# A mixture-of-experts stage that places its tokens three tiles at a time and scatters rows group by group

### What does this kernel compute?

```python
def _L0_ffn_ref(x, router_w, router_b, w1, w3, w2):      # E = 4 experts, K = 2 chosen, F = 1024
    xf = x.reshape(T, d)
    logits = xf @ router_w + router_b
    probs = jax.nn.softmax(logits, axis=-1)
    top_p, top_i = jax.lax.top_k(probs, K)
    top_p = top_p / jnp.sum(top_p, axis=-1, keepdims=True)
    gates = jnp.zeros((T, e), xf.dtype).at[jnp.arange(T)[:, None], top_i].add(top_p)
    h = jax.nn.silu(jnp.einsum('td,edf->etf', xf, w1)) * jnp.einsum('td,edf->etf', xf, w3)
    expert_out = jnp.einsum('etf,efd->etd', h, w2)
    return jnp.einsum('te,etd->td', gates, expert_out).reshape(b, s, d)
...
h = h + _L0_ffn_ref(_layernorm(h, axis=-1), L0_ffn_router_w, L0_ffn_router_b, L0_ffn_w1, L0_ffn_w3, L0_ffn_w2)
```

### What was edited?

The tokens' slots no longer depend on the total counts. Each expert has a region of its own in XS (17 blocks, so that XS has 68 blocks and not 36), and a token's row there is the count of earlier tokens of that expert, which TensorE sums with matmuls that go back over all earlier tiles (`rank`). `choose` and `place` work on one group of three tiles, and GpSimd scatters a group as soon as its slots are there. ScalarE's rounding and VectorE's splitting of the weights are put between the groups. A table gives each block its expert and its first row, which SyncE reads into a register ahead of each load; YS keeps the packed order, and SLOTI is formed for it at the end. The tokenizer zeroes 68 blocks. The softmax over four experts becomes one exponential of the difference of the two chosen logits.

```diff
-            with sp.Fori(0, NBLK) as j:
+            with sp.Fori(0, ROWS // BS) as j:
                 sp.dma_start(XS[bass.ds(j * BS, BS), :].rearrange("(c p) d -> p c d", p=P), ZERO[:]).then_inc(rows_zero, 16)
-            sp.wait_ge(rows_zero, 16 * NBLK)
+            sp.wait_ge(rows_zero, 16 * (ROWS // BS))
...
-ROWS = NBLK * BS
-BIG = 1.0e6
+REG = 17 * BS
+ROWS = E4 * REG
...
+        R = PY[0][:, 0:NT * E4].rearrange("p (n e) -> p n e", e=E4)
+        RL = (PT[:, 0], PR_)
...
+            sp.wait_ge(table, 1)
             sp.wait_ge(scattered, 16 * NSCAT)
 
+            def first(j):
+                return sp.value_load(TAB[0:1, 1, bass.ds(j, 1)], min_val=0, max_val=ROWS - BS)
+
             def load(j, par):
-                sp.dma_start(XG[:, par], rows(XS, j * BS)).then_inc(xg[par], 16)
+                sp.dma_start(XG[:, par], rows(XS, first(j))).then_inc(xg[par], 16)
...
-            pool.wait_ge(slots, 1)
-            pool.wait_ge(norm, GRPS)
             for i in range(NT):
+                if i % GT == 0:
+                    pool.wait_ge(norm, i // GT + 1)
+                    pool.wait_ge(slots, i // GT + 1)
                 n = B if i == CLS else P
                 for a in range(2):
-                    pool.indirect_dma_start(out=XS[:, :], out_offset=bass.IndirectOffsetOnAxis(ap=SLOTI[0:n, a, i:i + 1], axis=0),
+                    pool.indirect_dma_start(out=XS[:, :], out_offset=bass.IndirectOffsetOnAxis(ap=SLOTX[0:n, a, i:i + 1], axis=0),
...
-            run_steps(act, keep, GRPS)
-            act.wait_ge(gated, 2)
-            nc.scalar.activation(PR[:], PR[:], ACT.Exp).then_inc(rex, 1)
-            for m in range(NM):
+
+            def high_weights(m):
                 act.wait_ge(raw_in[m % 2], 16 * (m // 2 + 1))
                 nc.scalar.activation(halves(m)[0], RAW[:, m % 2], ACT.Copy, scale=WS).then_inc(wh, 1)
+
+            ahead = {3: (0,), 4: (1,), 5: (2,), 6: (3,), 7: (4, 5), 8: (6,), 9: (7,), 10: range(8, NM)}
+            for g in range(GRPS):
+                keep(g, g % 2, False)
+                for m in ahead.get(g, ()):
+                    high_weights(m)
+            act.wait_ge(apart, 1)
+            nc.scalar.activation(EX[:], DD[:], ACT.Exp).then_inc(rex, 1)
...
-            for n in range(GRPS):
+            def rank(g):
+                a, b = g * GT, (g + 1) * GT
+                pe.wait_ge(chosen, g + 1)
+                nc.tensor.matmul(R[:, a:b], SQ[:, 0], M[:, a:b], start=True, stop=False, skip_group_check=True)
+                nc.tensor.matmul(R[:, a:b], SQ[:, 1], EREG[:].rearrange("p (n e) -> p n e", n=1).broadcast_to([P, GT, E4]), start=False, stop=(g == 0), skip_group_check=True)
+                for t in range(b - 1):
+                    at = max(a, t + 1)
+                    mm = nc.tensor.matmul(R[:, at:b], SQ[:, 1], M[:, t:t + 1].broadcast_to([P, b - at, E4]), start=False, stop=(t == b - 2), skip_group_check=True)
+                mm.then_inc(ranked, 1)
+                for t in range(a, b):
+                    mm = nc.tensor.matmul(PY[1][:, 0:E4], SQ[:, 1], M[:, t], start=(t == 0), stop=(t == NT - 1), skip_group_check=True)
+                if b == NT:
+                    mm.then_inc(counted, 1)
+
+            pe.wait_ge(sq16, 3)
+            logits(0, 0, False)
+            for n in range(1, GRPS):
                 logits(n, n % 2, False)
-            pe.wait_ge(ranked, 1)
-            pe.wait_ge(sq16, 1)
-            for a in range(2):
-                mm = nc.tensor.matmul(PR_[:, 256 + a * E4:256 + (a + 1) * E4], SQ[:, a], TOT16[:], start=(a == 0), stop=(a == 1), skip_group_check=True)
-            mm.then_inc(ranked, 1)
+                rank(n - 1)
+            rank(GRPS - 1)
             pe.wait_ge(wl, NM)
...
-            with dve.Fori(0, GRPS) as m:
-                for t in range(GT):
-                    i = m * GT + t
-                    ins = nc.vector.tensor_scalar(XN[:, i], H[:, i, :], st.MEAN[:, bass.ds(i, 1)], st.RSTD[:, bass.ds(i, 1)], ALU.subtract, ALU.mult)
+            def normalise(g):
+                for i in range(g * GT, (g + 1) * GT):
+                    ins = nc.vector.tensor_scalar(XN[:, i], H[:, i, :], st.MEAN[:, i:i + 1], st.RSTD[:, i:i + 1], ALU.subtract, ALU.mult)
                 ins.then_inc(norm, 1)
+
+            normalise(0)
             dve.wait_ge(c_in, 16 * 5)
-            nc.vector.memset(SUMS[:, :, 0:32], 0.0).then_inc(sq16, 1)
             nc.vector.tensor_copy(SQ[:], SQF[:]).then_inc(sq16, 1)
-            dve.wait_ge(rl, CR + GRPS)
+            nc.vector.tensor_copy(EREG[:], REGION).then_inc(sq16, 1)
+            nc.vector.memset(OFF[:, 0], 0.0).then_inc(sq16, 1)
+            normalise(1)
...
-            link(nc.vector.memset(RK[:], 0.0))
-            for i in range(E4):
-                for j in range(i + 1, E4):
-                    link(nc.vector.tensor_tensor(GE[:], PR[:, :, i], PR[:, :, j], ALU.is_ge))
-                    link(nc.vector.tensor_tensor(RK[:, :, j], RK[:, :, j], GE[:], ALU.add))
-                    link(nc.vector.scalar_tensor_tensor(out=RK[:, :, i], in0=RK[:, :, i], scalar=1.0, in1=GE[:], op0=ALU.add, op1=ALU.subtract))
...
-            dve.sem_inc(slots, 1)
...
-            dve.sem_inc(table, 1)
-            for m in range(NM):
...
+            def choose(g):
+                now = tiles(g)
+                lg = LG[:, now]
+                dve.wait_ge(rl, CR + g + 1)
+                link(nc.vector.tensor_tensor(lg, RL[g % 2][:, 0:GT * E4].rearrange("p (n e) -> p n e", e=E4), each(RB[:]), ALU.add))
+                link(nc.vector.tensor_tensor(LESS[:, 0], lg.rearrange("p n (j i) -> p n j i", j=1).broadcast_to([P, GT, E4, E4]),
+                                             lg.rearrange("p n (j i) -> p n j i", i=1).broadcast_to([P, GT, E4, E4]), ALU.subtract))
+                link(nc.vector.tensor_tensor(LESS[:, 1], LESS[:, 0], TIE, ALU.is_ge))
+                link(nc.vector.tensor_reduce(RK[:, now], LESS[:, 1], AX.X, ALU.add))
+                nc.vector.scalar_tensor_tensor(out=M[:, now], in0=RK[:, now], scalar=1.5, in1=VALID[:, now].rearrange("p (n e) -> p n e", e=1).broadcast_to([P, GT, E4]), op0=ALU.is_lt, op1=ALU.mult).then_inc(chosen, 1)
+                for a in range(2):
+                    nc.vector.tensor_scalar(SEL[:, a, now], RK[:, now], float(a), None, ALU.is_equal).then_inc(step_done, 1)
+                count[0] += 2
+
+            def place(g):
+                now = tiles(g)
+                dve.wait_ge(step_done, count[0])
+                dve.wait_ge(ranked, g + 1)
+                for a in range(2):
+                    nc.vector.tensor_tensor(PICK[:, a], R[:, now], SEL[:, a, now], ALU.mult).then_inc(step_done, 1)
+                count[0] += 2
+                dve.wait_ge(step_done, count[0])
+                link(nc.vector.tensor_reduce(SLOT[:, :, now], PICK[:], AX.X, ALU.add))
+                nc.vector.tensor_copy(SLOTX[:, :, now], SLOT[:, :, now]).then_inc(slots, 1)
+
+            def split(m):
                 hi, lo = halves(m)
                 dve.wait_ge(wh, m + 1)
                 nc.vector.scalar_tensor_tensor(out=lo, in0=RAW[:, m % 2], scalar=WS, in1=hi, op0=ALU.mult, op1=ALU.subtract).then_inc(wl, 1)
+
+            splits = {1: (0,), 2: (1,), 3: (2,), 4: (3,), 5: (4, 5), 6: (6,), 7: (7,), 8: (8,), 9: (9, 10)}
+            for g in range(GRPS):
+                choose(g)
+                if g + 2 < GRPS:
+                    normalise(g + 2)
+                place(g)
+                for m in splits.get(g, ()):
+                    split(m)
+
+            dve.wait_ge(counted, 1)
+            link(nc.vector.tensor_scalar(NB[:], PY[1][:, 0:E4], 1.0 / BS, 127.5 / BS, ALU.mult, ALU.add))
+            link(nc.vector.tensor_scalar(NB[:], NB[:], MAGIC, None, ALU.add))
+            link(nc.vector.tensor_scalar(NB[:], NB[:], MAGIC, None, ALU.subtract))
...
+            link(nc.vector.tensor_scalar(OFF[:, 1], OFF[:, 1], float(ROWS - BS), None, ALU.min))
+            nc.vector.tensor_copy(TAB[:], OFF[:]).then_inc(table, 1)
...
+            nc.vector.tensor_tensor(SLOTI[:], SLOT[:], LESSY[:], ALU.subtract)
...
+            nc.vector.tensor_reduce(DD[:], GD[:], AX.X, ALU.add).then_inc(apart, 1)
+            split(NM - 1)
+            dve.wait_ge(rex, 1)
+            link(nc.vector.tensor_scalar(RD[:], EX[:], 1.0, None, ALU.add))
+            link(nc.vector.reciprocal(RD[:], RD[:]))
...
+            nc.vector.tensor_copy(GAB[:, 0], RD[:])
+            nc.vector.tensor_tensor(GAB[:, 1], RD[:], EX[:], ALU.mult)
...
-        YS = nc.dram_tensor("moe_ys", (ROWS, D), F32).ap()
+        YS = nc.dram_tensor("moe_ys", (NBLK * BS, D), F32).ap()
```

More of the change, by code:

```diff
@@ L1955, in experts @@
         SQ = s.sb("SQ", [P, 2, P], F16)
-        RC = s.sb("RC", [P, NBLK + NT], F32)
+        RC = s.sb("RC", [P, NBLK + NT + 5 * E4], F32)
         RW = s.sb("RW", [P, 2, E4], F32)
@@ L1959, in experts @@
         LG = s.sb("LG", [P, NT, E4], F32)
-        PR = s.sb("PR", [P, NT, E4], F32)
```

(110 more changed lines are left out.)

### Where does the old version spend its time?

One profiled execution on the slowest core, in us unless ns is written; L12 is line 12 of the kernel. 1 busy time (PEld: TensorE's weight loads), 2 busy tenths in 40 slices (PEclk: granted clock), 3 DMA queues, 4 the chain that ended last, 5 costly groups with the idle time before them and its releaser, 6 DMA issues. The chain is left out here.

```text
span 2091.7 us, 48283 instructions
## 1 busy us (share of the span) xinstructions
PE 1730.2 (83%) x17458; PEld 1301.7 (62%) x17475; DVE 1217.5 (58%) x2456; ACT 1021.6 (49%) x1525; POOL 527.7 (25%) x549
## 2 busy tenths in 40 slices
PE   7999946899998650089999999999349999996597
PEld 6888833566655450078888888888335566663255
DVE  4888855778877324033333333333467777764897
ACT  5777733666664223033333333333226666653697
POOL 3333322222221007700000000000253434310486
PEclk9999977999999655589999999999769999997799
DMA  8500041111110107311110011100432222211011
GB/s 271 179 2 2 1 144 31 30 28 35 29 33 20 46 0 244 117 32 36 35 30 30 30 39 32 30 30 26 126 101 61 72 72 59 71 40 46 25 37 39
DMA packets 113474, 120.77 MB, mean 58 GB/s; under 512 B 15761, under 2 KB 101281, under 8 KB 113057
## 3 DMA queue, kind: packets, MB, share of 16 engines
q1 hardware_dynamic: 107040, 101.71, 15.5%
q0 software_dynamic: 6272, 16.85, 2.6%
HBM read 56.03 MB, written 31.53 MB: 42 GB/s over the span
## 5 line engine op out<-in xcount | busy, mean ns | idle before, releaser
L1737 DVE TENSOR_REDUCE at_MX<-at_BANKS 128x4 f32<-128x1024 f32 (+1 forms) x224 | 267.5, 1219 | 104.4 <-PE at_BANKS L1315 104.4
L2314 DVE SCALAR_TENSOR_TENSOR moe_XN<-moe_P,moe_XN 128x512 f32<-128x512 f32 x144 | 99.6, 692 | 360.1 <-PE moe_P L2178 360.1
L1091 ACT ACTIVATE at_PT<-at_BANKS 128x1024 f32<-128x1024 f32 (+1 forms) x256 | 227.1, 916 | 165.6 <-PE at_BANKS L1348 162.8
L2094 ACT ACTIVATE moe_XN<-moe_P 128x512 f32<-128x512 f32 x144 | 86.0, 597 | 325.0 <-PE moe_P L2178 325.0
L2191 PE MATMUL moe_PY<-moe_W2H,moe_XN 128*128 x1152 | 200.3, 273 | 2.3 <-DVE moe_XN L2318 2.3
L2178 PE MATMUL moe_P<-moe_XN,moe_W1H 128*128 128x256 f16 x1152 | 197.7, 274 | 3.2 <-DVE moe_XN L2307 1.5
L2178 PE MATMUL moe_P<-moe_XN,moe_W3H 128*128 128x256 f16 x1152 | 197.2, 273 | 0.0
L2178 PE MATMUL moe_P<-moe_XN,moe_W1L 128*128 128x256 f16 x576 | 157.7, 274 | 0.0
L2178 PE MATMUL moe_P<-moe_XN,moe_W3L 128*128 128x256 f16 x576 | 157.4, 273 | 0.0
L2191 PE MATMUL moe_PY<-moe_W2L,moe_XN 128*128 x576 | 157.1, 273 | 0.0
L892 POOL DMA_INDIRECT at_YG<-moe_ys,SLOTI x2 | 1.7, 853 | 602.1 <-POOLq L66 601.8
(11 more groups left out here) (388 smaller groups left out, 4221.0 us busy)
## 6 DMA issues: line engine op xcount, KB each, us to landing
tok_X<-in_x SPq DMA_DIRECT2D x48, 256.0 KB, 3.7
moe_RAW<-in_w SPq DMA_DIRECT2D x12, 1024.0 KB, 6.1
moe_xs<-tok_ZERO SPq DMA_DIRECT2D x36, 256.0 KB, 2.5
moe_XG<-moe_xs SPq DMA_DIRECT2D x36, 256.0 KB, 2.7
moe_ys<-moe_YB SPq DMA_DIRECT2D x36, 256.0 KB, 2.2
at_KBA<-at_ZK SPq DMA_DIRECT2D x2, 4096.0 KB, 18.2
at_QS<-at_RH SPq DMA_DIRECT2D x128, 32.0 KB
at_QS<-at_RH SPq DMA_DIRECT2D x64, 64.0 KB
```

Of the source, the lines that this page charges most:

```text
L1091: nc.scalar.activation(PT[:, p % 4, :, 0:w_], slots.at(f"T{p}")[:, :, 0:w_], ACT.Exp, scale=SCALE).then_inc(pt, 1)
L1737: nc.vector.tensor_reduce(out, src, AX.X, ALU.max).then_inc(mx, 1)
L2094: nc.scalar.activation(SG[:, fp % 2], P13[:, fp % 2], ACT.Silu, scale=1.0 / WS).then_inc(sg, 1)
L2314: nc.vector.scalar_tensor_tensor(out=GF[:, fp % 2], in0=P13[:, 2 + fp % 2], scalar=1.0 / WS, in1=SG[:, fp % 2], op0=ALU.mult, op1=ALU.mult ...
```

### What were the times without the change?

| what | from the page and the trace |
|---|---|
| profiled execution | 2093.6 us, span 2091.7 us |
| busy share of the span | PE 83%, PEld 62%, DVE 58%, ACT 49%, POOL 25% |
| router groups on TensorE (first turn to last logits) | 713.24 to 769.17 us |
| granted TensorE clock, 720 to 800 us and 879 to 900 us | 0.50 |
| granted TensorE clock, 900 to 1400 us, PE busy share there | 1.00, over 99% |
| router matmuls (L2141) x132 | 29.9 us, mean 356 ns |
| normalising one tile on VectorE (L2225) x33 | 12.1 us, mean 411 ns |
| splitting one weight matrix on VectorE (L2303) x12 | mean 2.29 us |
| rounding one weight matrix on ScalarE (L2084) x12 | mean 1.91 us |
| scatter issues on GpSimd (L2068) x66 | 83.1 us, mean 1259 ns |
| zeroing XS in the tokenizer | 36 transfers of 256 KB |

### What was expected?

TensorE bounds the blocks; the wait before them shrinks. GpSimd's chain (725 us start, 84 + 24 + 8 us) and the TensorE/VectorE chain both end at 840 to 845 us; blocks start near 849 us, 45 us earlier: 2045 us, range 2030 to 2062 us.

### Did it help?

Change in run time: -3.1%.

| | before | after |
|---|---|---|
| median of four runs each, compared together | 2091.48 us | 2030.1 us (2017.56 to 2031.69) |
| ratio of after to before, 95% interval | | 0.969 [0.9648, 0.9732] |
| profiled execution, span | 2093.6 us, 2091.7 us | 2031.0 us, 2029.2 us |
| experts stage, first VectorE operation | 708.35 us | 706.53 us |
| first scatter issued | 787.09 us | 723.46 us |

The forecast was 2045 us, 45 us of gain; the gain is 61 us by the medians and 62.5 us between the two profiled spans. One of the four runs took 2017.56 us, about 12 us less than the next, and widens the interval; no trace of it was taken, so its cause stays open.

What follows compares the result with a forecast made beforehand.

Steps and rivals of the forecast that it cites:

- TensorE idles on the scatters, and the blocks themselves stay as they are: Before the 36 blocks: TensorE stands still 114.17 us until the first rows at 893.99 us; the blocks stay over 99% busy.
- GpSimd starts about 12 us after the stage's first router work, at 725 us: Start of scatters: two router groups of about 5.1 us, ranks and small VectorE steps from 713.2 us, so 725 us.
- The 66 issues take 84 us, and splits and normalising beside them add 32 us: GpSimd's scatters: 66 at 0.97 + 0.30 us, 12 splits add 24 us, normalising perhaps 8 us; last issued near 841 us.
- TensorE and VectorE need 9 to 12 us a group, last slots near 830 us: Group loop beside the scatters: logits, rank matmuls at about 0.1 us and split waits; then six more scatters, to 840-845 us.
- About 8 us from last issue to first block: After the last scatter, near 841 us: landing, register load and first rows, so TensorE starts its blocks near 849 us.
- The larger zeroing is off the path: Tokenizer: the larger zeroing lies early there and is off the path; no time was given for it.
- The prediction's strongest way to slower: Small VectorE work holds every scatter at 2.97 + 0.30 us, 216 us for 66; about 2140 us; slower had chance 0.03.

### Why the prediction had the path right and came out 17 us short

The cause of the gain. The kernel became faster, 2030.1 us against 2091.48 us, because GpSimd issues its 66 scatters, which copy the tokens' rows into the experts' buffer, from the first placed group on instead of after the last: the first issue moved from 787.09 to 723.46 us, and TensorE's first rows came at 828.10 us instead of 893.99 us. With GpSimd held until all slots were there, and nothing else changed, the kernel took 2100.5 us, 0.37% more than before the change: the whole gain of this kernel hangs on that early start. With the weight work put back behind the groups the new choice has its last slots about 12 us ahead of before; what the kernel would take in that order without the early start was not run.

- **TensorE idles on the scatters, and the blocks themselves stay as they are: right.** TensorE's busy time is 1743.4 us against 1730.2 us. From the first block's turn to the last matmul it was 592.7 us and is 594.6 us. One reading was off without consequence: the 114.17 us for which TensorE stood still count from the rank matmuls, which end at 779.82 us, and not from the last router logits.
- **GpSimd starts about 12 us after the stage's first router work, at 725 us: right.** It was 723.46 us, in a stage that began 1.8 us earlier.
- **The 66 issues take 84 us, and splits and normalising beside them add 32 us: this is the step that failed.** The 84 us are right: with splits of 16 columns the row of issues took 83.1 us. The added part is 15.5 us, not 32 us, and with it the whole row 98.6 us, not 116 us. The prediction took the 2.97 us of one stretched scatter, 2 us more than the 0.97 us of an undisturbed one, for all 12 splits (24 us) and put 8 us, for which it named no row, on the normalising. A split is the VectorE operation of 2.29 us that forms the low half of a weight matrix. In fact a scatter that starts while a split runs is held until that split has ended, and ends 0.85 us after it: split 739.92 + 2.29 = 742.21 us, scatter 740.97 + 2.09 = 743.06 us. So its cost is what is left of the split. In most groups the split began 0.23 us into a scatter, which still took its 0.97 us, and the next one had only 1.24 us of it left to wait out and became 2.09 us long. Normalising costs nothing here: a scatter at 743.36 us, in the midst of it, took 0.97 us. The Trainium skill, page "SBUF — State Buffer", section "Who interferes with whom", states that a VectorE instruction with two SBUF inputs contends with a GpSimd instruction that reads SBUF, and that of two that contend for the shared ports one is blocked and not slowed in proportion. The trace agrees in part. The split reads two tiles from SBUF, and all twelve held scatters end 0.84 to 0.85 us behind its end, whatever was left of it. But where a split began 0.23 us into a scatter, the two ran beside each other for 0.74 us and neither was blocked: they took their usual 2.29 and 0.97 us. Which access of the scatter is held, no run shows.
- **The row that would have given it.** The page before has 66 scatter issues with a mean of 1259 ns, beside the same 12 splits: (1259 - 971) x 66 = 19 us of stretch in all. From the forecast 725 us, with the 102.0 us that the row of issues took before and 4.9 us to the first rows, the blocks would have been forecast for about 832 us, 4 us from the 828.10 us measured.
- **TensorE and VectorE need 9 to 12 us a group, last slots near 830 us: too slow by 21 us, but not what set the end.** Between splits of successive groups 8.78 us passed (739.92, 748.70, 757.48 us), and the last slots stood at 809.3 us. Rank matmuls went at about 0.03 us each where 0.1 us was estimated from a pair that took 0.21 us. This term had to miss as well for the gain to come out so large: with slots at 830 us, six more issues of 1.27 us and the 6.0 us to the first rows would have put the blocks near 843 us, however short GpSimd's row was. With half the scatters left out GpSimd waited for the slots of every group, and the blocks started at 818.97 us: that is how far this second bound lies below the first.
- **About 8 us from last issue to first block: 6.0 us.** Before it was 4.9 us. The difference lies mostly between the last issue and the start of the load (2.03 us before, 3.10 us after). SyncE now reads the first row's place from the table there; that this read takes the time was not tried.
- **The weight work between the groups** was not priced by itself. With it put back behind the groups the kernel took 2038.71 us, and TensorE waited for the last split, not for rows. So it gives some 7 to 10 of the 61 us (7.2 us by the profiled spans, 10.0 us at the blocks' start), by keeping the weights ahead of the rows.
- **The larger zeroing is off the path: right.** 68 transfers instead of 36, and the experts stage starts at 706.53 us against 708.35 us.
- **The prediction's strongest way to slower**, every scatter held to 2.97 us by VectorE work, did not come about: 12 of 66 were stretched, one for each split.

In numbers, the blocks were forecast for 849 us and started at 828.1 us: 1.5 us from the first issue, 17.4 us from the row of issues (116 forecast, 98.6 measured), 2.0 us from the landing. Of the 65.9 us gained at the blocks' start 62.5 us reach the end of the span. 1.9 us go in the blocks, nearly all in the last of them. There the granted clock of TensorE was 0.84 over the last 11 us, a mean of its two levels: after TensorE had stood still for 2.31 us it was 0.50 (1.2 GHz) from 1415.7 to 1418.9 us, in which 16 matmuls ran, and 1.00 (2.4 GHz) from 1419.2 to 1422.4 us, in which 31 ran. The windows of the changed kernel (PE, PEld, DVE, ACT, POOL busy, clock, DMA share, GB/s):

```profile
1400.30:1410.30 10.00, 10.00 (x95) 8.95 (x93) 3.26 (x5) 2.23 (x4) 0.00 (x0) 1.00 0.01 2
1410.30:1421.30 11.00, 8.69 (x65) 6.97 (x63) 1.98 (x3) 2.23 (x4) 0.00 (x0) 0.84 0.08 25
```

Before, the same stretch had 1.00, though TensorE had stood still for 2.32 us in it; why the clock fell only after the change stays open:

```profile
1476.00:1487.00 11.00, 8.41 (x76) 7.07 (x73) 1.98 (x3) 2.46 (x5) 0.00 (x0) 1.00 0.08 25
```

Another 0.9 us go between the last matmul and the second attention's first statistics, and 0.6 us behind them; what makes these was not tried.

### What carries over to other kernels?

When one engine must issue a fixed row of work and another waits for the last of it, the gain of letting it start earlier is the difference of the two first issues, as long as its inputs keep ahead of it and the row itself gets no longer: here 63.6 us of first issue became 65.9 us at the blocks and 62.5 us at the end. Size interference by the mean of the whole group of instructions in the profile and not by the longest ones: the mean held the answer (19 us of stretch before, 15.5 us after), while one of the longest issues, taken for all twelve, gave 24 us, and with 8 us more for work that cost nothing the stretch was forecast at double its size. After such a change look for the next bound at once: here the group loop stands 9 us behind GpSimd, and the weights would have been later than the rows if their splits had stayed behind the groups.

### What did the runs show of the hardware?

- In the changed kernel each of the twelve scatter issues that started during a VectorE operation with two SBUF inputs (128x2048, 2.29 us) ended 0.84 to 0.85 us after that operation; one that started 0.23 us ahead of it was not stretched at all (0.97 us). Normalising tiles of 128x256 beside the scatters stretched none.
- Matmuls with a stationary operand of 128x128, loaded anew for each, and 12 moving columns followed one another every 0.027 us at the granted clock of 0.50, while each by itself showed 0.17 us: 29 of them in a row took 0.91 us, and 32 took 0.99 us.
